# Tail of a decoder layer rebuilt: centred output weights, statistics beside the projections, turned key weights, sums over batch lags as matmuls

**Profiler page.** How to read it: one execution, slowest core, us unless ns; L and a number is a source line. 1 busy time by engine, 2 the same in 40 slices (tenths; PEclk the granted TensorE clock), 3 DMA queues, 4 the chain that set the end, 5 groups by cost and what they waited for, 6 DMA issues and landing times.

```text
span 88.3 us, 1433 instructions; the slowest of 8 cores (85.7 to 88.3 us)
## 1 busy us (share of the span) xinstructions
PE 76.4 (87%) x510; PEld 56.2 (64%) x510; DVE 58.7 (67%) x161; ACT 34.8 (39%) x80; POOL 39.0 (44%) x63
## 2 busy tenths in 40 slices
PE   4960959999999399999999999996899969999880
PEld 4950648836946344766566445695898969997640
DVE  1138880647999999799998975725645254995540
ACT  5000520735857759876427440430011004453530
POOL 2032260118898990899999997122000020310400
PEclk9999999999999999999999999999999999999999
DMA  0869999863379983000000000000000000000001
GB/s 7 219 132 288 278 195 74 204 198 123 81 205 331 336 271 100 7 11 0 0 0 4 0 0 0 0 7 0 0 0 0 0 0 0 7 0 0 0 0 59
DMA packets 7735, 6.93 MB, mean 78 GB/s; under 512 B 2608, under 2 KB 6704, under 8 KB 7728
## 3 DMA queue, kind: packets, MB, share of 16 engines
q1 hardware_dynamic: 7728, 6.84, 30.1%
HBM read 6.71 MB, written 0.13 MB: 77 GB/s over the span
## 4 chain that ended last, share of the span: by engine, by line
PE 46%; DMA 13%; DVE 13%; POOL 12%; SPq 8%; issue 4%; ACT 1%; DVEq 0%; ACTq 0%
DMA router_sb<-in_router_w 13%; PE PS L346 10%; SPq L242 8%; PE PS L513 4%; POOL v_half L765 4%; PE PS L326 4%; PE PS L519 4%; PE PS L427 4%; PE PS L443 4%; PE PS L497 2%; PE PS L452 2%; DVE xc L911 2%; PE PS L398 2%; PE PS L411 2%; POOL v_part L754 1%
## 5 line engine op out<-in xcount | busy, mean ns | idle before, releaser
L911 DVE SCALAR_TENSOR_TENSOR xc<-PS,conv_w_sb,xc 128x446 f32<-128x446 f32 (+2 forms) x30 | 19.1, 672 | 5.1 <-ACT xc L574 4.9
L326 PE MATMUL PS<-before_own 128*128 128x128 f32 x102 | 15.5, 306 | 1.3 <-DVE before_own L858 1.3
L326 PEld LDWEIGHTS PS<-before_own 128*128 128x128 f32 x102 | 14.5, 219 | 1.7 <-DVE before_own L858 1.3
L346 PE MATMUL PS<-hT,w_x 128*128 128x448 f32 x36 | 15.5, 553 | 0.0
L346 PEld LDWEIGHTS PS<-hT,w_x 128*128 128x128 f32 x36 | 6.5, 198 | 4.6 <-issue 4.2
L574 ACT ACTIVATE xc<-PS,conv_w_sb 128x448 f32<-128x448 f32 x10 | 6.3, 626 | 6.6 <-PE PS L377 3.8
L613 ACT ACTIVATE xc<-xc 128x448 f32<-128x448 f32 x10 | 5.5, 575 | 6.0 <-DVE xc L911 6.0
L743 POOL TENSOR_TENSOR rs<-ve,mhalf 128x2 f32<-128x2 f32 x4 | 3.0, 742 | 8.6 <-DVE ve L869 8.6
L288 PE MATMUL PS<-ident_sb,x_all 128*128 128x128 f32 x16 | 4.1, 424 | 3.0 <-DVE x_all L874 3.0
L818 POOL TENSOR_TENSOR src<-xsd,ex_slot 128x512 f32<-128x512 f32 x6 | 6.2, 1074 | 0.0
L864 DVE BATCH_NORM_STATS2 st<-x_all 128x6 f32<-128x256 f32 x8 | 3.0, 416 | 4.6 <-DMA x_all<-in_x_past 4.6
(11 more groups left out here) (167 smaller groups left out, 142.1 us busy)
## 6 DMA issues: line engine op xcount, KB each, us to landing
x_all<-in_x_past SPq DMA_DIRECT2D x4, 256.0 KB, 5.4
experts_w<-in_ctxT SPq DMA_DIRECT2D x1, 1024.0 KB, 15.3
w_x<-in_w_x SPq DMA_DIRECT2D x1, 768.0 KB, 8.8
w_z<-in_w_z SPq DMA_DIRECT2D x1, 512.0 KB, 12.3
w_out_sb<-in_w_out SPq DMA_DIRECT2D x1, 512.0 KB, 12.3
w_qk<-in_w_qk SPq DMA_DIRECT2D x1, 512.0 KB, 11.6
cb_m<-in_cb_masks SPq DMA_DIRECT2D x1, 448.0 KB, 11.8
w_v<-in_w_v SPq DMA_DIRECT2D x1, 256.0 KB, 7.4
```

The source lines that it names most:

```text
L326: pe.matmul(PS[:, WARM_BANK, 0:P], before_own[:, :], before_own[:, :], start=True, stop=True)
L346: mm = pe.matmul(unit_psum(n), w_x[:, kd, m * P:(m + 1) * P], hT[:, kd, 2 * pair:2 * pair + 2, 0:PAST], start=(kd == 0), stop=(kd == KD - 1))
L911: dve.scalar_tensor_tensor(mine[:, :, tap:], unit_psum(n)[:, :, 0:PAST - tap], conv_w[:, m, HALO - tap:TAPS - tap], mine[:, :, tap:], ALU. ...
```

**Timings so far.**

| | before |
|---|---|
| time, median of 3 runs (lowest to highest) | 90.4 us (90.05 to 91.47) |
| span of the profiled execution, slowest core (all cores) | 88.3 us (85.7 to 88.3) |
| granted TensorE clock, eight cores | 0.959 to 1.000 |
| busy, slowest core: PE, DVE, ACT, POOL | 76.4, 58.7, 34.8, 39.0 us |
| chain that ended last, by engine | PE 46%, DMA 13%, DVE 13%, POOL 12%, SPq 8%, issue 4% |
| POOL on 128x128 in the tail, one pass | 0.46 us |

**Reference program.**

```python
x1 = x + ssm(norm(x))                        # ends in  yz * rsqrt(mean(yz^2) + eps) * norm_w @ W_out.T
h = norm(x1)
for e in range(4):                           # expert by token id, all three weights are ctx[e]
    out = where(expert_ids == e, (silu(h @ ctx[e].T) * (h @ ctx[e].T)) @ ctx[e], out)
x2 = x1 + out
h = norm(x2)
c = silu(shift(h) * conv_w[:, 0] + h * conv_w[:, 1])      # shift by one along the batch axis
q, k, v, g = silu(c @ Wq), c @ Wk, c @ Wv, c @ Wg
q, k = rotary(q), rotary(k)
scores = softmax(v @ router_w)               # two routes for each head
q = q * (score of the chosen route) / (count of that route so far);  k goes to its route
qk = (q . k where both have the same route, masked lower triangular) / sqrt(8)
o = qk @ v;  o = (o - mean(o)) * rsqrt(var(o) + eps)      # by head, then gated by silu(g)
y = x2 + o @ Wout
```

**Patch.** The output weights are centred over their 256 columns, and the core's own rows are centred too, so that x1 comes out with mean zero; the mean is a 257th column and is added back at the end. The x1 rows are transposed as they are; their mean square, its power, a diagonal matrix and a matmul with ones give the scale, which is multiplied in after the expert projection. For the second norm and the convolution, two tap-weighted copies of the centred x2 are multiplied by diagonal matrices of the scale. Only keys are rotated, by the lag, through weights prepared on GpSimd; each lag has its key projection, and these stand ahead of the values. The score and the count leave the query and enter the last norm as a factor on epsilon, computed on ScalarE and GpSimd. The sums over lags are matmuls with the identity. The counts of `keep_warm` are changed, and 'ones' replaces the half-filled constant.

```diff
-WARM_START, WARM_GATE, WARM_NORM, WARM_MASK, WARM_ROUTE, WARM_VALUES, WARM_HEADS = 10, (2, 1), 8, 2, 6, 4, (3, 3)
+WARM_START, WARM_GATE, WARM_NORM, WARM_TURN, WARM_SCALE, WARM_ROUTE, WARM_HEADS = 10, (2, 1), 2, 2, 12, 3, (2, 2)
...
+                mm = pe.matmul(PS[:, 3, 0:D + 1], yzT[:, m, :], w_out[:, m, :], start=(m == 0), stop=(m == MZ - 1))
...
             keep_warm(WARM_NORM)
-            pe.wait_ge(h2_ready, 1)
+            pe.wait_ge(x1_ready, 1)
             for kd in range(KD):
-                mm = pe.transpose(PS[:, 0, kd * P:(kd + 1) * P], h2[:, kd * P:(kd + 1) * P], ident[:, :])
-            mm.then_inc(h2T_ps, 1)
-            keep_warm(WARM_MASK)
+                mm = pe.transpose(PS[:, X1T_BANK, kd * P:(kd + 1) * P], x1[:, kd * P:(kd + 1) * P], ident[:, :])
+            mm.then_inc(x1T_ps, 1)
+            keep_warm(WARM_TURN)
...
+                if m == 0:
+                    pe.wait_ge(diag2_ready, 1)
+                    pe.matmul(PS[:, RS_BANK, 0:P], ones[:, :], diag2[:, :], start=True, stop=True).then_inc(rs_all_ps, 1)
...
-            keep_warm(WARM_NORM)
-            pe.wait_ge(h3_ready, 1)
+            keep_warm(WARM_SCALE)
+            pe.wait_ge(tap3_ready, 2)
+            pe.wait_ge(diag3_ready, 1)
             for kd in reversed(range(KD)):
-                mm = pe.transpose(PS[:, 4 + kd, 0:P], h3[:, kd * P:(kd + 1) * P], ident[:, :])
-            mm.then_inc(h3T_ps, 1)
...
+                cols = slice(kd * P, (kd + 1) * P)
+                pe.matmul(PS[:, XC3_BANKS[kd], 0:P], x2_tap[:, 1, cols], diag3[:, :], start=True, stop=False)
+                pe.matmul(PS[:, XC3_BANKS[kd], OWN:P], x2_tap[:, 0, cols], diag3[:, 0:P - OWN], start=False, stop=True)\
+                    .then_inc(xc3_ps, 1)
+            def project3(where, weights, tokens=P, first=False):
+                for i, kd in enumerate(reversed(range(KD))):
+                    if first:
                         pe.wait_ge(xc3_ready, i + 1)
...
-                                       start=(i == 0), stop=(i == KD - 1))
-                mm.then_inc(pr_ps, 1)
+                    mm = pe.matmul(where, weights(kd), xc3[:, kd, 0:tokens], start=(i == 0), stop=(i == KD - 1))
+                return mm
             keep_warm(WARM_ROUTE)
...
-            project3(PS[:, 1, 0:P], lambda kd, n: w_delta[:, kd, :, :].rearrange("p h d -> p (h d)"), 1)
-            project3(PS[:, 6, 0:2 * DK], lambda kd, n: w_qk[:, kd, n * P:(n + 1) * P], 2)
-            project3(PS[:, 3, 0:2 * DK], lambda kd, n: w_qk[:, kd, (2 + n) * P:(3 + n) * P], 2)
-            project3(PS[:, 7, 0:DV], lambda kd, n: w_v[:, kd, n * P:(n + 1) * P], KD)
-            project3(PS[:, 0, 0:DV], lambda kd, n: w_g[:, kd, n * P:(n + 1) * P], KD)
-            pe.wait_ge(v_sb, 1)
-            keep_warm(WARM_VALUES)
+            project3(PS[:, GAP_BANK, 0:P], lambda kd: w_delta[:, kd, :, :].rearrange("p h d -> p (h d)"), first=True)\
+                .then_inc(gap_ps, 1)
+            project3(PS[:, Q_BANK, 0:P], lambda kd: w_qk[:, kd, 0:DK]).then_inc(q_ps, 1)
+            pe.wait_ge(w_k_ready, 1)
+            for lag in range(B):
+                mm = project3(PS[:, K_BANK, pair_columns(lag)],
+                              lambda kd: w_k[:, lag - 1, kd, :] if lag else w_qk[:, kd, DK:2 * DK], (B - lag) * OWN)
+            mm.then_inc(k_ps, 1)
+            for n in range(KD):
+                mm = project3(PS[:, V_BANK, n * P:(n + 1) * P], lambda kd: w_v[:, kd, n * P:(n + 1) * P])
+            mm.then_inc(v_ps, 1)
+            for n in range(KD):
+                mm = project3(PS[:, G_BANK, n * P:(n + 1) * P], lambda kd: w_g[:, kd, n * P:(n + 1) * P])
+            mm.then_inc(g_ps, 1)
...
             pe.wait_ge(prod_ready, 1)
             for vd in range(KD):
-                pe.matmul(PS[:, 2 + vd, 0:NPAIR * OWN], heads_m[:, vd, :], prod[:, :, :].rearrange("p n t -> p (n t)"),
-                          start=True, stop=True).then_inc(weights_ps, 1)
-            keep_warm(WARM_VALUES)
+                pe.matmul(PS[:, WEIGHT_BANKS[vd], 0:NPAIR * OWN], heads_m[:, vd, :],
+                          prod[:, :, :].rearrange("p n t -> p (n t)"), start=True, stop=True).then_inc(weights_ps, 1)
+            pe.wait_ge(eps_ready, 1)
+            for kd in range(KD):
+                pe.matmul(PS[:, VAR_BANKS[kd], 0:P], heads_m[:, kd, :], eps_own[:, :], start=True, stop=False)
+            for kd in range(KD):
+                pe.wait_ge(weighed, kd + 1)
+                for lag in range(B):
+                    mm = pe.matmul(PS[:, O_BANKS[kd], lag * OWN:P], ident[:, :],
+                                   pairs(pv[:, kd, :, :], lag).rearrange("p n t -> p (n t)"),
+                                   start=(lag == 0), stop=(lag == B - 1))
+                mm.then_inc(o_ps, 1)
             for kd in range(KD):
                 pe.wait_ge(sq3_ready, kd + 1)
-                pe.matmul(PS[:, VAR_BANKS[kd], 0:P], heads_m[:, KD, :], o_sq[:, kd, :], start=True, stop=True)\
+                pe.matmul(PS[:, VAR_BANKS[kd], 0:P], heads_m[:, KD, :], o_sq[:, kd, :], start=False, stop=True)\
                   .then_inc(var_ps, 1)
                 keep_warm(WARM_HEADS[kd])
             for kd in range(KD):
                 pe.wait_ge(og_ready, kd + 1)
...
+            act.wait_ge(in_out, 32)
+            for m in range(MZ):
+                act.activation(hm[:, m, :, :], w_out[:, m, 0:D].rearrange("p (k t) -> p k t", t=P), ACT.Copy, accum_out=w_sum[:, m:m + 1]).then_inc(w_sum_ready, 1)
...
+            act.activation(x2_tap[:, 0, :], x_own[:, :], ACT.Copy, accum_out=own_sum_x[:, :]).then_inc(own_centred, 1)
             unit_silu(8)
-            scale_w_out(2)
...
+            act.activation(own_mean[:, :], own_sum_x[:, :], ACT.Copy, scale=-1.0 / D).then_inc(own_centred, 1)
...
+            act.activation(x_own[:, :], x_own[:, :], ACT.Identity, bias=own_mean[:, :]).then_inc(own_centred, 1)
+            def centre_w_out(m):
+                act.wait_ge(w_mean_ready, 1)
+                act.activation(w_out[:, m, 0:D], w_out[:, m, 0:D], ACT.Identity, scale=norm_w[:, m:m + 1],
+                               bias=w_mean[:, m:m + 1]).then_inc(w_out_ready, 1)
+            centre_w_out(0)
             unit_silu(9)
-            scale_w_out(3)
+            for m in range(1, MZ):
+                centre_w_out(m)
...
+            act.wait_ge(x1_ready, 1)
+            act.activation(x1_sq[:, :], x1[:, :], ACT.Square, scale=float(D) ** -0.5, accum_out=ms2[:, :]).then_inc(ms2_ready, 1)
+            act.wait_ge(rs2_ready, 1)
+            act.activation(diag2[:, :], ident[:, :], ACT.Copy, scale=rs2[:, :]).then_inc(diag2_ready, 1)
+            act.wait_ge(rs_all_ps, 1)
+            act.activation(rs_all[:, :], PS[:, RS_BANK, 0:P], ACT.Copy).then_inc(rs_all_ready, 1)
             for m in range(KD):
-                act.wait_ge(up_ps, m + 1)
-                act.activation(sg[:, m, :], PS[:, 1 + m, 0:P], ACT.Silu).then_inc(sg_ready, 1)
...
-            act.wait_ge(h3T_ps, 1)
-            act.activation(acc3[:, 0, :, :], by_batch(PS[:, 4, 0:P]), ACT.Identity, scale=conv3_w[:, 0, 1:2])\
...
+                act.wait_ge(up_ready, m + 1)
+                act.activation(sg[:, m, :], up[:, m, :], ACT.Silu).then_inc(sg_ready, 1)
+            act.wait_ge(rs3_ready, 1)
+            act.activation(diag3[:, :], ident[:, :], ACT.Copy, scale=rs3[:, :]).then_inc(diag3_ready, 1)
             for n, kd in enumerate(reversed(range(KD))):
-                act.wait_ge(conv3, n + 1)
-                act.activation(xc3[:, kd, :], acc3[:, kd, :, :].rearrange("p b t -> p (b t)"), ACT.Silu).then_inc(xc3_ready, 1)
-            act.wait_ge(route, 2)
-            act.activation(th[:, :], PS[:, 1, 0:P], ACT.Tanh, scale=0.5).then_inc(th_ready, 1)
-            act.wait_ge(th_ready, 1)
-            act.activation(th[:, :], th[:, :], ACT.Abs, scale=0.5 * float(QK) ** -0.5).then_inc(th_ready, 1)
-            act.wait_ge(pr_ps, 2)
-            act.activation(q_act[:, :, :], PS[:, 6, 0:2 * DK].rearrange("p (s t) -> p s t", s=2), ACT.Silu)\
-               .then_inc(q_sb, 1)
-            act.wait_ge(pr_ps, 4)
-            act.activation(v[:, :, :], PS[:, 7, 0:DV].rearrange("p (k t) -> p k t", k=KD), ACT.Copy).then_inc(v_sb, 1)
-            act.wait_ge(pr_ps, 5)
-            act.activation(g[:, :, :], PS[:, 0, 0:DV].rearrange("p (k t) -> p k t", k=KD), ACT.Silu).then_inc(g_sb, 1)
+                act.wait_ge(xc3_ps, n + 1)
+                act.activation(xc3[:, kd, :], PS[:, XC3_BANKS[kd], 0:P], ACT.Silu).then_inc(xc3_ready, 1)
+            act.wait_ge(route, 1)
+            act.activation(gap[:, :], PS[:, GAP_BANK, 0:P], ACT.Abs).then_inc(gap_ready, 1)
+            act.wait_ge(q_ps, 1)
+            act.activation(pairs(q, 0).rearrange("p n t -> p (n t)"), PS[:, Q_BANK, 0:P], ACT.Silu).then_inc(q_sb, 1)
+            act.wait_ge(v_ps, 1)
+            for lag in range(B):
```

(184 more changed lines are left out.)

124 lines of the change are left out of this document (42 added, 82 removed).

**Predicted.** The tail was taken as a chain in which engines take turns; 0.35 us gained at its end and about 0.35 us lost ahead of it sum near zero, and half a microsecond for overlaps gave 89.9 us, range 88.3 to 91.0.

**After the run.** Run time went up by 4.8%.

| | before | after |
|---|---|---|
| time, median of 4 runs (lowest to highest) | 90.33 us (90.05 to 91.47) | 94.78 us (94.17 to 100.35) |
| after / before, 95% interval | | 1.0476 (1.0425 to 1.0526) |
| span of the profiled execution, slowest core (all cores) | 88.3 us (85.7 to 88.3) | 92.8 us (89.7 to 92.8) |
| granted TensorE clock, eight cores | 0.959 to 1.000 | 0.908 to 0.981 |
| start of the write of x1, slowest core | 59.22 us | 59.31 us |

The change made the kernel 4.8% slower. On the slowest core nearly all of it lies behind x1: x1 is started 0.09 us later and the last addition 4.46 us later. Single runs of either kernel, such as the one of 100.35 us, were lengthened by a lower clock on the cores of one die or by one late core, and the ratios leave such runs out.

What follows compares the result with a forecast made beforehand.

Steps and rivals of the forecast that it cites:

- the wait of TensorE for the factor: Late tail: TensorE waits, ahead of the lag sums, for the epsilon factor, done near 80.4 us after the table load.
- The experts' start 1.95 us early: First norm: its statistics run beside transposes and projections, which start 1.95 us earlier.
- x2, the output of the expert layer: End of the expert layer: x2 comes about 1.7 us before the 70.14 us of the kernel before.
- the scale and SiLU "a little late": Expert layer: the scale joins before the SiLU, a little late for the second projection; no separate size given.
- The second norm: From x2 to the route: merged matmul pairs give little more; the route, before at 75.02 us, comes about 1.95 us early.
- The twelve fillers ahead of it: Second norm: twelve fillers, estimated 2.8 us, hold TensorE longer than the statistics take.
- the gain at the route: Start of the route: about 1.95 us early, then given back by work ahead of the pair weights and the epsilon factor.
- The five summing passes ahead of the tail: ScalarE from 47.14 us: five passes take 2.5 us, so the SiLU that fed the chain starts about 0.35 us later.
- The last scaling: End of the chain: starts near 84.3 us against 84.67 before, 0.35 us gained.
- The half microsecond that was taken off for overlaps: Whole kernel: half a microsecond allowed for overlaps that the count of the epsilon path misses.
- the strongest other case named: Tail: if the epsilon factor doesn't end last, the route's 1.95 us mostly stay: 88.3 us; faster by over 2%, chance 0.25.
- A slower case: Whole kernel: slower by over 2%, chance 0.10.

**Why the prediction was wrong.**

The main cause of the slowdown is one wait of TensorE, placed in front of work that did not need it and left empty. The factor on epsilon reached TensorE 2.48 us after that engine had finished its work, and the sums over lags stood behind it. The clock then was granted at half, 1.2 GHz, on six of eight cores, for the sums, the variances and the output projection: 8.06 us from the factor to the last addition on the slowest core against 5.24 us on a core at full clock, so 2.82 us. With ten filler matmuls, which compute nothing that is used, put in the wait, the clock held on all cores and the ratio to the kernel before went from 1.048 to 1.016; with the factor moved behind the sums instead it went to 0.999. That move takes 1.80 us of order out of the chain besides. A smaller cause stands earlier in the tail: a product on VectorE was held up beside a GpSimd addition, which cost 0.87 us.

Point by point:

- Forecast 89.9 us in a range up to 91.0; measured 94.78 us. The forecast was a chain of durations taken at full clock, and this is the step that failed. It named the wait of TensorE for the factor and placed its end near 80.4 us (measured 82.1), but it took nothing for the clock behind an idle wait, where the runs show 2.82 us. It should have: the change removes the eight fillers that stood around the values and the pair weights, and on the page before, where such fillers stand in the long waits of the tail, the clock strip is at 9 throughout. With all fillers of its tail left out, the kernel before fell to half clock there and took 1.058 of its time.
- The experts' start 1.95 us early was right (60.97 against 62.84, 1.87). x2, the output of the expert layer, was to come 1.7 us early and came 0.5 us early. The term that was mis-sized is the scale and SiLU "a little late": the product behind the SiLU now has both operands in SBUF and took 1.15 us instead of 0.29, because GpSimd added the turned key weights meanwhile. With that addition moved, the product took 0.29 us and the tail was 0.88 us shorter. Counted from the write of x1, x2 then came 1.44 us sooner than in the kernel before, so about 0.3 us of the forecast gain was missing for other reasons. The Trainium skill, page "SBUF — State Buffer", section "Who interferes with whom", says that a VectorE instruction with two SBUF inputs contends with a GpSimd instruction that reads SBUF. The trace agrees: 1.15 us beside the addition and 0.29 us without it, and the scaling just ahead, with one of its inputs in PSUM, took 0.29 us beside the same addition. In the kernel before, the product had one input in PSUM as well, and GpSimd was idle beside it.
- The second norm was forecast at 4.63 us from x2 to the route and took 4.96 us. The twelve fillers ahead of it, forecast to hold TensorE longer than the statistics take, did so by 0.1 us: they took 2.84 us, forecast 2.8, and ended just after the power (0.72 us against 0.55 us in the trace before) and the diagonal on ScalarE (0.40 us). Behind them the chain has 1.10 us of the merged matmul pairs and 0.70 us of three more fillers. The forecast gave these no figures, so which of its terms was short stays open.
- That the gain at the route would be given back was right in kind: values in four pieces, gate, table load, exponential, two GpSimd passes, square. It took 7.5 us from route to factor, forecast 7.3. Nearly all of the error at the factor is inherited from the start at 74.61 instead of 73.07.
- The five summing passes ahead of the tail were forecast at 2.5 us, and to delay a SiLU by 0.35 us (2.5 us from 47.14 is a delay of 0.30). They started 0.40 us apart, not 0.50, as the next one starts before the last has been read out, and the SiLU started at 49.36 against 49.34. Nothing was lost there.
- The last scaling was forecast at 84.3 us. It started at 85.96 us on a core at full clock and at 88.23 us on the slowest. Taken over the whole tail, from the write of x1 to the last addition, the forecast comes to 26.2 us and the slow kind of core took 30.9: 2.8 us are the clock, 0.9 the product on VectorE, and 1.0 are what is left of the misses above with 0.3 us behind the factor.
- The half microsecond that was taken off for overlaps went the wrong way, and the strongest other case named was a faster one. A slower case had a chance of 0.10 and no mechanism, though the mechanism was in the list of constants at the head of the diff.

The rest of the change is good: once the factor stands behind the sums and GpSimd's addition runs later, its tail is 25.42 us against 26.54 us, and the kernel is 1.4% faster than before (ratio 0.9861, 0.9816 to 0.9905). It was the order and the idle wait that cost the time, not the work.

**What to carry to other kernels.**

In a latency-bound tail, list every wait of TensorE after a change and ask of each two things: does what stands behind it in the queue need what it waits for, and what keeps the engine busy meanwhile. Moving three lines was worth 4.8% of the time before, and fillers in one wait 3.2%. When an operand moves from PSUM to SBUF on VectorE, look at what GpSimd does at that moment. To compare kernels whose cores start at different times, measure from a common event to the end on every core: those differences repeated to 0.05 us or better wherever the clock was equal, where the runs scattered by a per cent and more.

**What the runs showed of the hardware.**

- The same idle stretch does not always have the same effect. After 2.48 us idle the clock was at 0.5 on six of eight cores in one profile and on one of eight in another, where the stretch stood 0.9 us earlier in the tail. What decides between the cores stays open. The clock fell at different moments too: on one core it was down before the wait had ended, on the slowest only after a microsecond of matmuls. With the stretch filled, in two profiles, or cut to 0.40 us by the move of the factor, in two more, it fell on none of the eight cores before the last matmul. The Trainium skill, page "TensorE: Matmul & The Clock Gate", section "What's actually happening", says that the array's clock is throttled by default and that activity releases it; the two levels and the role of activity agree with these traces (0.50 and 1.00).
- Once down, the clock stayed down through 6.8 us on each of the six cores, although TensorE was busy almost without a break (on the slowest core the windows from 84 to 90 us). On the one core with GpSimd's addition moved it was down about half as long, and the tail lost 1.63 us instead of 2.82. So an idle wait of 2.5 us can cost as much again behind it.
- A VectorE instruction held up by GpSimd shows no idle time. It shows as a long instruction (1.15 us) that ends just after the GpSimd one (65.38 and 65.23 us), and the chain of waits books it as VectorE's own work.
